# Layer norms of a two-layer graph network: squares and last products moved from VectorE to ScalarE

## The chip, the cores and the metric

The kernel runs on one core of a Trainium2 chip. The metric is device time in microseconds (us), the median of the timed runs. The engines are TensorE (PE in the profile; its weight loads are PEld), VectorE (DVE), ScalarE (ACT), GpSimd (POOL) and SyncE (SP, which here only issues DMAs). Each takes its own instructions in their order, and they wait for one another by semaphores.

## The reference, cut to what matters

Two message-passing layers over 6,250 nodes with 160 features each and 206,250 edges. After each layer the nodes are added to the layer's output and normalised:

```python
def _layernorm(x, axis=-1, eps=1e-05):
    m = jnp.mean(x, axis=axis, keepdims=True)
    v = jnp.var(x, axis=axis, keepdims=True)
    return (x - m) / jnp.sqrt(v + eps)
...
    edge_index = jnp.stack([src, dst])
    x = _layernorm(x + _L0_gnn_ref(x, edge_attr_16, edge_attr_4, ..., edge_index), axis=-1)
    x = _layernorm(x + _L1_gnn_ref(x, src, dst, edge_attr_64, edge_attr_4, ...), axis=-1)
    return x
```

Layer 0 is an attention layer; its output before the norm is twice the node plus two products of the aggregated messages with `Wps` and `Wpv`. Layer 1 is a convolution over the same edges; its output needs products of the normalised nodes (`lin1`, `si`) and of the aggregated messages (`lin2`). The change touches nothing but how `x - m` is squared and how it is divided by the root.

## The kernel before, in words

The nodes stay on the chip in one tile, `nodes`, of 128 partitions x 49 blocks x 160 float32. The stages follow one another, each with its own block of instructions per engine: attention input, attention edges, segment softmax, attention aggregate, attention output, convolution edges, convolution output. The change touches the two output stages, here called A (`attention_output`, from 5053 to 5164.5 us of the span) and B (`conv_output`, from 7493 us to the end). The edge stages in between do not change.

The norm of a chunk of 7 blocks (128 x 1120 elements; in B the last seven blocks are two chunks of 4 and 3) is done by `norm(c, p)`, eight phases p, each one instruction of VectorE that raises the semaphore `phase` and waits for the one before: 0 sums the features, 1 makes the mean, 2 subtracts it, 3 squares, 4 sums the squares, 5 makes the variance, 6 takes the reciprocal of the root (ScalarE makes the root in between, `Sqrt`), 7 multiplies. Each engine runs a loop over steps m, written out by hand, and the phases are spread over these steps. I number the steps of a period from 0, the first step (m a multiple of 7) in which a chunk is complete.

Stage A, step m, with a lag of 14 steps between its two halves. "u" is the update of a block by the attention output, "t" the tables for the convolution, made from normalised nodes:

- TensorE: the two transposes u of block m (L1131, L1132), the two transposes t of block m-14 (L1137, L1138), the product u of block m-1 (L1143, L1144; needs the feature copy of block m-1), the product t of block m-15 (L1151, L1153; needs its feature copy and, since there are two result banks, VectorE's addition t of block m-17).
- ScalarE: feature copy u of block m (L1163), feature copy t of block m-14 (L1169), table copy of block m-15 (`ao_out`, L1177), and in step 3 of a period the root (L1181).
- VectorE: addition u of block m-1 (L1099), then the norm phases (step 0: phases 0 and 1; 1: phase 2; 2: phase 3; 3: phases 4 and 5; 4: phase 6; 5: phase 7), then the addition t of block m-16 (L1120; needs the table copy of ScalarE's step m-1), and in step 3 also `share`, seven instructions of some 2.0 us for a later chunk (L1056 to L1064).

Stage B, step m, with four banks of transposes, four of products and four copies:

- TensorE: three transposes of block m (L1424), three products of block m-1 (L1430 to L1432; need the feature copy of block m-1).
- ScalarE: feature copy of block m (L1441), and in step 4 of a period the root (L1446).
- VectorE: addition of block m-1 (L1401), and the norm (step 0: phases 0 and 1; 1: phase 2; 2: phase 3; 3: phases 4 and 5; 5: phases 6 and 7). SyncE writes a chunk out after its phase 7.

Of the kernel before, what the change touches and what calls it, by code (L numbers as in the profile page):

```python
# [21 lines left out]
ALU = mybir.AluOpType  # L22
ACT = mybir.ActivationFunctionType
# [989 lines left out]
def attention_output(nc, g):  # L1013
# [3 lines left out]
    with ExitStack() as ctx:  # L1017
# [18 lines left out]
        with nc.Block() as block:  # L1036
# [14 lines left out]
            @block.vector  # L1051
            def _(dve):
                def share(c):

                    a, z = SEVENS[c]
                    dve.tensor_scalar(den[:, a:z, :], agg[:, a:z, C:C + H], 1e-16, None, ALU.add).then_inc(shared, 1)  # L1056
                    dve.wait_ge(shared, 3 * c + 1)
                    dve.reciprocal(rden[:, a:z, :], den[:, a:z, :]).then_inc(shared, 1)
                    dve.wait_ge(shared, 3 * c + 2)
                    heads = agg[:, a:z, 0:CS].rearrange("p b (h c) -> p b h c", h=H)  # L1060
                    dve.tensor_tensor(heads, heads, rden[:, a:z, :].unsqueeze(3).to_broadcast([P, 7, H, AS]), ALU.mult)
                    heads = agg[:, a:z, CS:C].rearrange("p b (x h c) -> p b x h c", x=3, h=H)
                    for x in range(3):
                        ins = dve.tensor_tensor(heads[:, :, x, :, :], heads[:, :, x, :, :],  # L1064
                                                rden[:, a:z, :].unsqueeze(3).to_broadcast([P, 7, H, AV]), ALU.mult)
                    ins.then_inc(shared, 1)

                def norm(c, p):

                    a, z = SEVENS[c]  # L1070
                    x, spread = nodes[:, a:z, :], [P, 7, C]
                    if p:
                        dve.wait_ge(phase, 8 * c + p)
                    if p == 0:
                        dve.wait_ge(updated, z)
                        ins = dve.tensor_reduce(mean[:, :], x, AX, ALU.add)
                    elif p == 1:
                        ins = dve.tensor_scalar(mean1[:, :], mean[:, :], 1.0 / C, None, ALU.mult)
                    elif p == 2:
                        ins = dve.tensor_tensor(x, x, mean1[:, :].unsqueeze(2).to_broadcast(spread), ALU.subtract)  # L1080
                    elif p == 3:
                        ins = dve.tensor_tensor(square[:, :, :], x, x, ALU.mult)
                    elif p == 4:
                        ins = dve.tensor_reduce(var[:, :], square[:, :, :], AX, ALU.add)
                    elif p == 5:
                        ins = dve.tensor_scalar(var1[:, :], var[:, :], 1.0 / C, EPS, ALU.mult, ALU.add)
                    elif p == 6:
                        dve.wait_ge(rooted, c + 1)
                        ins = dve.reciprocal(inv[:, :], dev[:, :])
                    else:  # L1090
                        ins = dve.tensor_tensor(x, x, inv[:, :].unsqueeze(2).to_broadcast(spread), ALU.mult)
                    ins.then_inc(phase, 1)

                share(0)
                for m in range(BLOCKS + LAG + 2):
                    b = m - 1
                    if 0 <= b < BLOCKS:
                        dve.wait_ge(u_mapped, b + 1)
                        dve.scalar_tensor_tensor(nodes[:, b, :], nodes[:, b, :], 2.0, bo_u[b % 2][:, 0:C], ALU.mult, ALU.add)\  # L1099
                            .then_inc(updated, 1)  # L1100
                    c, at = (m - 7) // 7, m % 7
                    if 0 <= c < len(SEVENS):
                        if at == 0:
                            norm(c, 0)
                            norm(c, 1)
                        elif at == 1:
                            norm(c, 2)
                        elif at == 2:
                            norm(c, 3)
                        elif at == 3:  # L1110
                            norm(c, 4)
                            norm(c, 5)
                        elif at == 4:
                            norm(c, 6)
                        elif at == 5:
                            norm(c, 7)
                    b = m - LAG - 2
                    if 0 <= b < BLOCKS:
                        dve.wait_ge(tabled, b + 1)
                        dve.tensor_tensor(nodes[:, b, :], nodes[:, b, :], bo_t[b % 2][:, C:2 * C], ALU.add).then_inc(added, 1)  # L1120
                    if at == 3 and m // 7 + 1 < len(SEVENS):
                        share(m // 7 + 1)
# [33 lines left out]
            @block.scalar  # L1156
            def _(act):
                for m in range(BLOCKS + LAG + 1):
                    b = m
                    if b < BLOCKS:  # L1160
                        act.wait_ge(u_turned, b + 1)
                        wait(act, u_mapped, b - 1)
                        act.activation(feat_u[b % 2][:, :, :].rearrange("p i q -> p (i q)"), bt_u[b % 2][0:V3, 0:2 * P], ACT.Copy)\  # L1163
                            .then_inc(u_kept, 1)
                    b = m - LAG
                    if 0 <= b < BLOCKS:
                        act.wait_ge(t_turned, b + 1)
                        wait(act, t_mapped, b - 1)
                        act.activation(feat_t[b % 2][:, :, :].rearrange("p i q -> p (i q)"), bt_t[b % 2][0:V3, 0:2 * P], ACT.Copy)\  # L1169
                            .then_inc(t_kept, 1)  # L1170
                    b = m - LAG - 1
                    if 0 <= b < BLOCKS:
                        c = b // 7
                        act.wait_ge(t_mapped, b + 1)
                        if b % 7 == 0:
                            wait(act, stored[c % 2], 32 * (c // 2))
                        act.activation(out[c % 2][:, b % 7, :], bo_t[b % 2][:, 0:C], ACT.Copy).then_inc(tabled, 1)  # L1177
                    c = (m - 10) // 7
                    if m % 7 == 3 and 0 <= c < len(SEVENS):
                        act.wait_ge(phase, 8 * c + 6)  # L1180
                        act.activation(dev[:, :], var1[:, :], ACT.Sqrt).then_inc(rooted, 1)  # L1181
# [161 lines left out]
def conv_output(nc, g):  # L1343

    w, banks, agg, nodes, io = g["w"], g["banks"], g["agg1"], g["nodes"], g["io"]
    with ExitStack() as ctx:
# [12 lines left out]
        with nc.Block() as block:  # L1359
# [8 lines left out]
            def _(dve):  # L1368
                def norm(c, p):
# [6 lines left out]
                    if p == 0:  # L1376
                        dve.wait_ge(added, z)
                        wait(dve, phase[u], 8 * (c // 2))
                        ins = dve.tensor_reduce(mean[u][:, 0:n], x, AX, ALU.add)  # L1379
                    elif p == 1:  # L1380
                        ins = dve.tensor_scalar(mean1[u][:, 0:n], mean[u][:, 0:n], 1.0 / C, None, ALU.mult)  # L1381
                    elif p == 2:
                        ins = dve.tensor_tensor(x, x, mean1[u][:, 0:n].unsqueeze(2).to_broadcast(spread), ALU.subtract)  # L1383
                    elif p == 3:
                        ins = dve.tensor_tensor(square[u][:, 0:n, :], x, x, ALU.mult)  # L1385
                    elif p == 4:
                        ins = dve.tensor_reduce(var[u][:, 0:n], square[u][:, 0:n, :], AX, ALU.add)  # L1387
                    elif p == 5:
                        ins = dve.tensor_scalar(var1[u][:, 0:n], var[u][:, 0:n], 1.0 / C, EPS, ALU.mult, ALU.add)  # L1389
                    elif p == 6:  # L1390
                        dve.wait_ge(rooted, c + 1)
                        ins = dve.reciprocal(inv[u][:, 0:n], dev[u][:, 0:n])  # L1392
                    else:
                        ins = dve.tensor_tensor(x, x, inv[u][:, 0:n].unsqueeze(2).to_broadcast(spread), ALU.mult)  # L1394
                    ins.then_inc(phase[u], 1)

                for m in range(1, BLOCKS + 7):
# [4 lines left out]
                    for c, (_, z) in enumerate(LATE0):  # L1402
# [2 lines left out]
                            norm(c, 1)  # L1405
                        elif m == z + 1:
                            norm(c, 2)
                        elif m == z + 2:
                            norm(c, 3)
                        elif m == z + 3:  # L1410
                            norm(c, 4)
                            norm(c, 5)
                        elif m == z + 5:
                            norm(c, 6)
                            norm(c, 7)

            @block.tensor
            def _(pe):
# [15 lines left out]

            @block.scalar
            def _(act):
                for m in range(BLOCKS + 6):
                    if m < BLOCKS:
                        act.wait_ge(turned, m + 1)
                        wait(act, mapped, m - 3)  # L1440
                        act.activation(feat[m % 4][:, :, :].rearrange("p i q -> p (i q)"), b_t[m % 4][:, 0:3 * P], ACT.Copy)\  # L1441
                            .then_inc(kept, 1)
                    for c, (_, z) in enumerate(LATE0):
                        if m == z + 4:
                            act.wait_ge(phase[c % 2], 8 * (c // 2) + 6)
                            act.activation(dev[c % 2][:, 0:z - LATE0[c][0]], var1[c % 2][:, 0:z - LATE0[c][0]], ACT.Sqrt).then_inc(rooted, 1)  # L1446
# [117 lines left out]
```

## Time and profile before

| | us |
|---|---|
| median of 3 timed runs | 7580.55 (7576.22 to 7588.29) |
| profiled execution, its time | 7573.3 |
| profiled execution, its span | 7571.5 |
| stage A in the trace | 5053 to 5164.5 |
| stage B in the trace | 7493 to 7569, then the last store |

Times in the trace count from the start of the span. A bracket behind a row, as in [0.85 <-DVE nodes L1120], is the time for which the engine had been idle and what released it. The clock column PEclk is the share of TensorE's full clock that was granted: 1.00 is 2.4 GHz, 0.50 is 1.2 GHz. A row "x2" merges two instructions.

### The profile page before, as it was taken

The page shows a single profiled execution, that of the slowest core. Times are in us where ns is not written, and L with a number is a line of the kernel's source. Part 1 is how long each engine was busy: PE and PEld are TensorE (multiplying, and loading weights), DVE is VectorE, ACT ScalarE, POOL GpSimd, SP SyncE. Part 2 cuts the span into 40 slices and gives each one's busy share as a digit, 9 for nine tenths or more (in the row PEclk, how much of TensorE's full clock was granted, in tenths as well). Part 3 has the DMA queues.
Part 4 walks back from the last instruction along what each step waited for, and adds up shares of the span by engine and source line. Part 5 has one row for each costly group of instructions (what it writes and reads, how often), then busy time and mean ns, then how long its engine had stood idle before and what let it go on. Part 6 is the DMA issues. An engine that isn't in the chain of part 4 may idle for free. (4 is left out here: it accounts for less than half of the span.)

```text
span 7571.5 us, 205027 instructions
## 1 busy us (share of the span) xinstructions
PE 6843.4 (90%) x48227; PEld 5791.5 (76%) x48227; DVE 7331.3 (97%) x18161; ACT 5297.0 (70%) x18642; POOL 5371.1 (71%) x5500
## 2 busy tenths in 40 slices
PE   5999999999999999999999759987999999999998
PEld 4888888888888888888888758885666666666666
DVE  6999999999999999999999889998999999999998
ACT  3777777777777777777777534436888888888885
POOL 4777777777777777777777436655777777777773
PEclk7999999999999999999999979999999999999999
DMA  4444444444444444444444348753333333333332
GB/s 126 111 113 114 113 114 112 114 112 113 114 112 114 112 114 113 113 113 112 114 112 113 93 143 241 242 164 80 95 96 95 95 95 96 95 95 95 95 96 66
DMA packets 873837, 865.74 MB, mean 114 GB/s; under 512 B 472096, under 2 KB 681376, under 8 KB 873248
## 3 DMA queue, kind: packets, MB, share of 16 engines
q0 software_dynamic: 241920, 413.20, 21.6%
q1 hardware_dynamic: 631264, 447.63, 20.9%
q10 hardware_dynamic: 576, 4.01, 0.1%
q8 instruction: 33, 0.54, 0.0%
q14 instruction: 44, 0.36, 0.0%
HBM read 715.80 MB, written 148.44 MB: 114 GB/s over the span
## 5 line engine op out<-in xcount | busy, mean ns | idle before, releaser
L1240 POOL DMA_INDIRECT agg<-tab_conv,ce_idx x1808 | 1756.3, 971 | 652.7 <-issue 550.2
L475 POOL DMA_INDIRECT ae_from_dst<-tab_dst,ae_idx x1616 | 1635.7, 1012 | 492.3 <-issue 492.3
L471 POOL DMA_INDIRECT ae_from_src<-tab_src,ae_idx x1616 | 1533.8, 949 | 561.3 <-issue 492.1
L1334 PE MATMUL psum<-ce_prod,ce_plain 128*128 128x384 f32 x3616 | 1551.0, 511 | 3.9 <-ACT ce_prod L1310 3.9
L1310 ACT ACTIVATE ce_prod<-ce_raw,ce_y 128x64 f32<-128x64 f32 x5424 | 1465.2, 333 | 0.0
L1336 PEld LDWEIGHTS psum<-ce_prod,ce_plain 128*128 128x128 f32 x3616 | 688.1, 190 | 480.0 <-issue 2.3
L711 ACT ACTIVATE ae_first_t<-psum 128x512 f32<-128x512 f32 (+1 forms) x1212 | 732.2, 604 | 436.6 <-PE psum L616 436.1
L1308 ACT ACTIVATE ce_prod<-ce_raw,ce_y 128x160 f32<-128x160 f32 x1808 | 753.3, 417 | 401.5 <-DVE ce_raw L1259 401.5
L636 PE MATMUL psum<-pack_sb,ae_first_t 128*128 128x200 f32 x3232 | 839.9, 342 | 3.7 <-ACT ae_mapped L724 3.7
L616 PE MATMUL psum<-pack_sb,ae_first 128*128 128x128 f32 (+1 forms) x4848 | 746.4, 277 | 0.0
L625 PE MATMUL psum<-pack_sb,ae_second 128*128 128x128 f32 x3232 | 507.0, 279 | 234.0 <-DVE ae_second L577 208.4
L947 POOL TENSOR_TENSOR ag_exval<-ag_val,ag_wide 128x384 f32<-128x384 f32 x452 | 413.4, 915 | 371.9 <-ACT ag_exval L965 201.0
L1324 PE MATMUL psum<-pack_sb,agg 64*128 64x224 f32 x3616 | 467.3, 376 | 208.2 <-DVE ce_prod L1298 201.1
L1336 PE MATMUL psum<-ce_prod,ce_plain 128*128 128x96 f32 x3616 | 647.0, 261 | 0.0
L1334 PEld LDWEIGHTS psum<-ce_prod,ce_plain 128*128 128x128 f32 x3616 | 547.1, 191 | 129.8 <-issue 129.8
L616 PEld LDWEIGHTS psum<-pack_sb,ae_first 128*128 128x128 f32 (+1 forms) x4848 | 540.6, 141 | 112.7 <-ACT ae_first_t L711 100.9
L1007 PE MATMUL psum<-ag_exval,ag_hot 128*128 128x164 f32 x3616 | 568.8, 312 | 57.1 <-DVE agg L995 43.2
L625 PEld LDWEIGHTS psum<-pack_sb,ae_second 128*128 128x128 f32 x3232 | 361.1, 144 | 333.9 <-issue 292.8
L1263 DVE TENSOR_TENSOR ce_outer<-agg,ce_y 128x1152 f32<-128x1152 f32 x452 | 607.9, 1345 | 0.0
L761 ACT ACTIVATE ae_second<-agg,ae_y_mid 128x192 f32<-128x192 f32 x1616 | 599.4, 449 | 0.0
L1007 PEld LDWEIGHTS psum<-ag_exval,ag_hot 128*128 128x128 f32 x3616 | 512.5, 190 | 113.4 <-DVE agg L995 62.9
L637 PEld LDWEIGHTS psum<-pack_sb,ae_first_t 128*128 128x128 f32 x3232 | 588.0, 191 | 0.0
(220 smaller groups left out, 18357.0 us busy)
## 6 DMA issues: line engine op xcount, KB each, us to landing
ag_val<-h_dram SPq DMA_DIRECT2D x452, 320.0 KB, 3.3
h_dram<-ae_hout SPq DMA_DIRECT2D x404, 320.0 KB, 2.7
agg<-in_query SPq DMA_DIRECT2D x452, 128.0 KB
ae_rin<-in_rin SPq DMA_DIRECT2D x404, 128.0 KB
agg<-tab_conv,ce_idx POOLq DMA_INDIRECT x1808
ae_from_src<-tab_src,ae_idx POOLq DMA_INDIRECT x1616
ae_from_dst<-tab_dst,ae_idx POOLq DMA_INDIRECT x1616
ce_y<-in_ey SPq DMA_DIRECT2D x452, 20.0 KB
```

The source lines that it names most:

```text
L471: pool.indirect_dma_start(from_src[t.slot4][:, k, :], None, g["tab_src"], bass.IndirectOffsetOnAxis(ap=idx[t.slot4][:, k:k + 1], axis=0))\
L475: pool.indirect_dma_start(from_dst[t.slot4][:, k, :], None, g["tab_dst"], bass.IndirectOffsetOnAxis(ap=idx[t.slot4][:, 4 + k:5 + k], axis=0))\
L616: ins = pe.transpose(b_t[(b + 1) % 2][0:rows, P * k:P * k + P], first[t.slot][:, k, lo:lo + rows], w("ident"))
L625: ins = pe.transpose(b_t[b % 2][:, P * k:P * k + P], what, w("ident"))
L636: pe.matmul(b_m[:, i, 0:200], first_t[0][:, edges(2 * half + i)], w("m1_0"), start=True, stop=False)
L711: act.activation(first_t[b][0:rows, :], b_t[(b + 1) % 2][0:rows, :], ACT.Copy).then_inc(kept, 1)
L1007: ins = pe.matmul(banks[t.slot4][:, 0:W], hot[t.slot4][:, k, :], exval[t.slot4][:, k, :], start=(k == 0), stop=(k == 3))
L1240: pool.indirect_dma_start(node[t.slot8][:, k, :], None, g["tab_conv"], bass.IndirectOffsetOnAxis(ap=idx[t.slot8][:, k:k + 1], axis=0))\
L1308: act.activation(prod[t.slot][:, k, 0:160], raw[t.slot][:, k, 0:160], ACT.Identity, scale=y[t.slot8][:, k, 0:1])
L1310: ins = act.activation(prod[t.slot][:, k, 192 + 96 * x:256 + 96 * x], raw[t.slot][:, k, 160:WW], ACT.Identity, scale=y[t.slot8][:, k, x + ...
L1334: pe.matmul(b_a[t.slot4], plain[t.slot4][:, k, :], prod[t.slot][:, k, 96:480], start=(k == 0), stop=False, skip_group_check=True)
L1336: ins = pe.matmul(b_a[t.slot4][:, 96:384].rearrange("p (x c) -> p x c", x=3)[:, :, CS:96], plain[t.slot4][:, k, :], prod[t.slot][:, k, 0:9 ...
```

## The change

In both stages phases 3 and 7 leave VectorE. Phase 3 becomes one `Square` of ScalarE over the whole chunk, issued at the end of its step 2. Phase 7 becomes one `Identity` with the scale taken from a column of `inv` per block, so seven for a chunk, issued at the end of ScalarE's step 5 in A and its step 6 in B; the last of the seven raises `phase`. Each is preceded by a wait for the phase before it. In A they stand after the table copy of that step, in B after the feature copy. The order of everything else is as it was.

```diff
                     elif p == 2:
                         ins = dve.tensor_tensor(x, x, mean1[:, :].unsqueeze(2).to_broadcast(spread), ALU.subtract)
-                    elif p == 3:
-                        ins = dve.tensor_tensor(square[:, :, :], x, x, ALU.mult)
...
-                    elif p == 6:
+                    else:
                         dve.wait_ge(rooted, c + 1)
                         ins = dve.reciprocal(inv[:, :], dev[:, :])
-                    else:
-                        ins = dve.tensor_tensor(x, x, inv[:, :].unsqueeze(2).to_broadcast(spread), ALU.mult)
                     ins.then_inc(phase, 1)
...
-                        elif at == 2:
-                            norm(c, 3)
...
-                        elif at == 5:
-                            norm(c, 7)
...
                         act.activation(out[c % 2][:, b % 7, :], bo_t[b % 2][:, 0:C], ACT.Copy).then_inc(tabled, 1)
-                    c = (m - 10) // 7
+                    c = (m - 7) // 7
+                    if m % 7 == 2 and 0 <= c < len(SEVENS):
+                        act.wait_ge(phase, 8 * c + 3)
+                        act.activation(square[:, :, :], nodes[:, 7 * c:7 * c + 7, :], ACT.Square).then_inc(phase, 1)
+                    if m % 7 == 5 and 0 <= c < len(SEVENS):
+                        act.wait_ge(phase, 8 * c + 7)
+                        for i in range(7):
+                            ins = act.activation(nodes[:, 7 * c + i, :], nodes[:, 7 * c + i, :], ACT.Identity, scale=inv[:, i:i + 1])
+                        ins.then_inc(phase, 1)
...
-                        elif m == z + 2:
-                            norm(c, 3)
...
-                            norm(c, 7)
...
-                for m in range(BLOCKS + 6):
+                for m in range(BLOCKS + 7):
...
+                    for c, (a, z) in enumerate(LATE0):
+                        if m == z + 2:
+                            act.wait_ge(phase[c % 2], 8 * (c // 2) + 3)
+                            act.activation(square[c % 2][:, 0:z - a, :], nodes[:, a:z, :], ACT.Square).then_inc(phase[c % 2], 1)
+                        if m == z + 6:
+                            act.wait_ge(phase[c % 2], 8 * (c // 2) + 7)
+                            for b in range(a, z):
+                                ins = act.activation(nodes[:, b, :], nodes[:, b, :], ACT.Identity, scale=inv[c % 2][:, b - a:b - a + 1])
+                            ins.then_inc(phase[c % 2], 1)
```

## Rows read from the trace of the kernel before

**Rows 1.** The page, part 1: busy time of each engine, share of the span, instructions.

```profile
PE 6843.4 (90%) x48227; PEld 5791.5 (76%) x48227; DVE 7331.3 (97%) x18161; ACT 5297.0 (70%) x18642; POOL 5371.1 (71%) x5500
```

**Rows 2.** Busy time by stretches: stretch, length, engines (instructions), PEclk, DMA share, GB/s.

```profile
5079.36:5094.08 14.72, 13.04 (x83) 12.18 (x82) 11.72 (x26) 6.44 (x21) 0.00 (x0) 0.81 0.08 24
5094.08:5107.76 13.68, 11.31 (x86) 10.24 (x84) 12.09 (x28) 6.28 (x22) 0.00 (x0) 1.00 0.14 43
5147.94:5164.50 16.56, 12.46 (x84) 10.07 (x81) 11.33 (x24) 8.67 (x29) 0.00 (x0) 1.00 0.23 71
...
7532.63:7542.00 9.37, 8.62 (x68) 8.38 (x66) 8.60 (x15) 3.44 (x9) 0.00 (x0) 0.84 0.02 8
```

**Rows 3.** Timeline of DVE in one period of A: start, duration, engine, line, operation, [idle before].

```profile
5094.08 1.32 DVE L1076 TENSOR_REDUCE ao_mean<-nodes 128x7 f32<-128x1120 f32 x1
...
5097.90 1.32 DVE L1082 TENSOR_TENSOR ao_square<-nodes 128x1120 f32<-128x1120 f32 x1
...
5099.59 1.31 DVE L1084 TENSOR_REDUCE ao_var<-ao_square 128x7 f32<-128x1120 f32 x1
...
5101.02 0.31 DVE L1120 TENSOR_TENSOR nodes<-nodes,psum 128x160 f32<-128x160 f32 x1
...
5107.40 0.32 DVE L1099 SCALAR_TENSOR_TENSOR nodes<-nodes,psum 128x160 f32<-128x160 f32 x1 [1.14 <-PE psum L1144]
```

**Rows 4.** Timeline of PE in the same period of A, and behind the last chunk.

```profile
5101.48 0.46 PE L1151 MATMUL psum<-pack_sb,ao_feat_t 96*128 96x128 f32 x2 [0.24 <-DVE nodes L1120]
...
5106.78 0.33 PE L1143 MATMUL psum<-pack_sb,ao_feat_u 96*128 96x64 f32 x2
...
5157.24 0.39 PE L1151 MATMUL psum<-pack_sb,ao_feat_t 96*128 96x128 f32 x2
```

**Rows 5.** Timeline of ACT in the same period of A.

```profile
5098.49 0.30 ACT L1177 ACTIVATE ao_out<-psum 128x160 f32<-128x160 f32 x1 [0.82 <-PE psum L1153]
...
5101.15 0.21 ACT L1181 ACTIVATE ao_dev<-ao_var 128x7 f32<-128x7 f32 x1 [0.43 <-DVE ao_var L1086]
...
5104.85 0.30 ACT L1177 ACTIVATE ao_out<-psum 128x160 f32<-128x160 f32 x1 [1.68 <-PE psum L1153]
5105.07 0.38 ACT L1163 ACTIVATE ao_feat_u<-psum 96x256 f32<-96x256 f32 x1
```

**Rows 6.** Groups of instructions by line, ACT in B: count, busy us, mean ns, idle before.

```profile
L1441 ACT ACTIVATE co_feat<-psum 128x384 f32<-128x384 f32 x49 | 23.2, 488 | 34.0 <-PE psum L1424 34.0
```

**Rows 7.** Timeline of ACT in the convolution: activations scaled by a column, back to back.

```profile
5178.92 0.43 ACT L1308 ACTIVATE ce_prod<-ce_raw,ce_y 128x160 f32<-128x160 f32 x1 [14.87 <-DVE ce_raw L1259]
5179.25 0.81 ACT L1310 ACTIVATE ce_prod<-ce_raw,ce_y 128x64 f32<-128x64 f32 x3
```

**Rows 8.** Timeline of ACT early in A, where PEclk is 0.50.

```profile
5082.21 0.38 ACT L1163 ACTIVATE ao_feat_u<-psum 96x256 f32<-96x256 f32 x1
...
5084.98 0.38 ACT L1163 ACTIVATE ao_feat_u<-psum 96x256 f32<-96x256 f32 x1
```

**Rows 9.** Timeline of PE in B: two steps before and two after its gap.

```profile
7495.10 0.50 PE L1424 MATMUL psum<-pack_sb,agg 128*128 128x128 f32 x3
...
7496.05 0.50 PE L1424 MATMUL psum<-pack_sb,agg 128*128 128x128 f32 x3
...
7508.14 0.54 PE L1430 MATMUL psum<-pack_sb,co_feat 128*128 128x96 f32 x2 [2.09 <-ACT co_feat L1441]
...
7509.27 0.85 PE L1424 MATMUL psum<-pack_sb,agg 128*128 128x128 f32 x3
...
7511.09 0.85 PE L1424 MATMUL psum<-pack_sb,agg 128*128 128x128 f32 x3
```

**Rows 10.** Timeline of DVE in B: the subtractions (phase 2) of the first and sixth chunk.

```profile
7503.02 1.31 DVE L1383 TENSOR_TENSOR nodes<-nodes,co_mean 128x1120 f32<-128x1120 f32 x1
...
7553.70 1.31 DVE L1383 TENSOR_TENSOR nodes<-nodes,co_mean 128x1120 f32<-128x1120 f32 x1
```

**Rows 11.** Groups of instructions by line, ACT in A: its one table load.

```profile
L1181 ACT ACT_TABLE_LOAD x1 | 1.3, 1283 | 0.0
```

More of the change, by code:

```diff
@@ L1383, in norm @@
                         ins = dve.tensor_tensor(x, x, mean1[u][:, 0:n].unsqueeze(2).to_broadcast(spread), ALU.subtract)
-                    elif p == 3:
-                        ins = dve.tensor_tensor(square[u][:, 0:n, :], x, x, ALU.mult)
                     elif p == 4:
@@ L1389, in norm @@
                         ins = dve.tensor_scalar(var1[u][:, 0:n], var[u][:, 0:n], 1.0 / C, EPS, ALU.mult, ALU.add)
-                    elif p == 6:
+                    else:
                         dve.wait_ge(rooted, c + 1)
                         ins = dve.reciprocal(inv[u][:, 0:n], dev[u][:, 0:n])
-                    else:
-                        ins = dve.tensor_tensor(x, x, inv[u][:, 0:n].unsqueeze(2).to_broadcast(spread), ALU.mult)
                     ins.then_inc(phase[u], 1)
@@ L1442, in _ @@
                             .then_inc(kept, 1)
-                    for c, (_, z) in enumerate(LATE0):
+                    for c, (a, z) in enumerate(LATE0):
[7 more added lines that the diff above has]
+                            ins.then_inc(phase[c % 2], 1)
                         if m == z + 4:
```

## The prediction

> **What bounds the kernel now.** I read the busy times first: VectorE is busy for 97% of the span, ScalarE for 70% [rows 1]. That average belongs to the edge stages, which this change leaves alone. So I read only the two output stages, by stretches: in a steady period of A (the seven steps of a chunk, 13.68 us) TensorE is busy for 11.31, VectorE for 12.09 and ScalarE for 6.28 [rows 2]. VectorE is the fullest, but the timelines show that the loop is tight elsewhere too: TensorE waits for VectorE's addition t, 0.24 us here and in other steps up to 0.9 [rows 4], VectorE waits 1.14 for TensorE [rows 3], and ScalarE waits for both [rows 5]. In B the chain of waits runs from VectorE's phase 5 to the root on ScalarE, to the feature copy behind it, to TensorE, which had been idle for 2.09 us [rows 9]. The question is therefore not how much VectorE loses but what stands behind the new instructions in ScalarE's order.
>
> **What is removed and added.** For each chunk VectorE loses two instructions of 1.32 us [rows 3]; back to back they start 1.24 apart, so 2.5 us a period. ScalarE gets a Square over 1120 elements. No Square is in the trace. Its copies take 0.30 us for 160 elements and 0.38 for 256 [rows 5], 0.488 for 384 [rows 6]: 0.83 ns an element over the whole stretch, 0.90 over its last part, so 1.10 to 1.16 us; I take 1.12. It also gets seven scaled Identities of 160 elements. The same form takes 0.41 to 0.43 us and the next starts 0.33 behind it [rows 7]; I take 0.32 each, 2.24 for seven (2.2 to 3.0, if they don't overlap).
>
> The Trainium skill ("ScalarE: Activation LUTs", section "Rules for kernel authors") says of multiplications to use VectorE and not ScalarE. The rows agree for the last product (2.24 us against 1.32) and not for the square (1.12 against 1.32); by that rule alone both moves would cost, by the rows only one does.
>
> **A, a steady period.** I count from the transposes u of step 0, which lie 1.41 us ahead of phase 0 at 5094.08, so at 5092.67 [rows 3]; S(k) is the start of step k on TensorE, which takes 1.44 us when nothing waits.
>
> - Steps 0 to 2 hold no moved work: as before, ScalarE's table copy of step 2 starts at 5.82 (5098.49 less 5092.67) [rows 5]. Behind it comes the Square, from 6.04 to 7.16. Phase 2 has ended long before, so it waits for nothing.
> - Phase 4 started at 6.92 (5099.59) [rows 3]; now it waits for the Square, 7.20. The chain phase 4, phase 5, addition t (0.15 us later the product t, [rows 3, 4]) is VectorE's bound on TensorE in step 3 to 4, so the 1.24 us freed in front of it buy nothing: S(5) moves from 9.43 to 9.69. What VectorE gained is lost in waiting for the Square, by 0.26 us.
> - Then `share`, 2.0 us, holds VectorE until 10.88; addition t of step 4 ends at 11.49, S(6) is 12.24 (11.98 before), and ScalarE's table copy of step 5 starts at 12.46 (12.18 before) [rows 5].
> - Behind that copy come the seven Identities, 12.68 to 14.92. The reciprocal is ready at 11.3, so no wait for it. Queued behind them is the feature copy u of step 6, which stood right behind the table copy (5105.07, 12.40) [rows 5] and now ends at 15.3. TensorE's product u of the next period's step 0 needs it; it started at 14.11 (5106.78) [rows 4] and now starts at 15.4. TensorE can run one step ahead of ScalarE and no further, which covers 1.0 us of the 2.24; the rest shows. VectorE's addition u of that step and phase 0 of the next chunk follow it.
>
> So a period grows by 0.26 and about 1.0, taken as 1.3: 13.68 to 15.0. VectorE's freed 1.32 in step 5 is no gain either, since it only waited there for TensorE.
>
> **A, the sum.** Chunks 2 to 4: 3 x 1.3. Chunk 1, half of it at TensorE's low clock (0.81 in that stretch [rows 2], where a step takes 2.77 us, 5082.21 to 5084.98 [rows 8], and covers the Square): 1.0. Chunk 5, whose period has no `share`: 1.0. Chunk 0: the Square ends 0.4 before the old square did, the products cost: 0.4 net. Chunk 6 has only the t half. Phase 0 is at 5147.94 [rows 2]; the Square goes behind a table copy and ends 5.5 us after it, phase 4 is 1.0 later than before, the Identities end 11.6 after it, and the product t behind them starts at 12.0 where it started at 9.3 (5157.24) [rows 4]: 2.7. Nothing follows in A that could win this back; the last store and stage B's loads wait for it. Sum: 3.9 + 1.0 + 1.0 + 0.4 + 2.7 = 9.0 us. Ends: 5 (Square 1.10, half of each stall hidden) to 14 (Identities at 0.42).
>
> **B.** I count from phase 2 (subtraction). Before, ScalarE waited for phase 5 at its step 4 with all copies ahead done. Now it takes the Square right behind phase 2, 1.35 to 2.47, phase 4 starts 2.51 (before, 2.93), so the root comes 0.4 earlier. But the feature copies of steps 3 and 4 now stand behind the Square and those of the next period's steps 0 and 1 behind the Identities. With TensorE at full clock (a step 0.95 us, 7495.10 to 7496.05 [rows 9]) the Identities end at 7.6, the next copy at 8.1, the addition of step 1 follows at 9.1 and the next phase 2 at 9.3. At the low clock (a step 1.82, 7509.27 to 7511.09 [rows 9]) the same chain gives 11.85. Between the first and sixth phase 2 lie 50.68 us [rows 10], 10.14 a period; new, 5 x 9.31 = 46.6 to 5 x 11.85 = 59.3, so -4.1 to +8.6. Which clock? The old period had one gap of TensorE of some 2.1 us, followed by steps at the low clock from 7508.14 to past 7511.09 [rows 9], and one period whose gap was short took only 9.37 [rows 2]; the new one has two gaps of 1.45. I take half of the time at either level: 10.6 a period, +2.2. The tail, from phase 5 of the sixth chunk to the end, took 11 us as a chain of VectorE's phases; followed through with the new order it takes the same within 0.5 us, since the Square is shorter and the products (2.24, 1.28, 0.96 us for 7, 4 and 3 blocks) longer.
>
> **Sum.** 9.0 + 2.2 = 11.2 us. On the profiled execution, 7573.3 us (span 7571.5, 1.8 around it), 7584.5. This execution lies 7.25 below the median of the runs shown, 7580.55; on that median it is 7592, +0.15%.
>
> **Rivals.**
>
> - *ScalarE's work is covered and VectorE's relief counts.* For: ScalarE is idle for over half of A [rows 2]. Then a steady period loses the 2.5 us, A some 7 x 2.5 = 17.4, B 4.1: 7559. Against: it decides on whether the seven Identities together take under 1.0 us, the time that TensorE runs ahead; the rows say 2.24.
> - *TensorE's clock falls in A.* The gaps grow from 0.9 us at most to 1.3, with 1.1 twice before. Steps at 2.77 in place of 1.44 make a period 19.4 in place of 15.0, five of them 22 us; for half to all of that 7603 to 7614. For: B's gaps of 2.1 were followed by 1.2 GHz [rows 9]. Against: gaps of 0.9 were not (clock 1.00 [rows 2]).
> - *Tables.* One table load is in A, 1.28 us [rows 11]. If Square and Sqrt lie in different tables, each chunk has two: the Square's delays phase 4 by 1.28 in A (7 x 1.28 = 9.0), the root's is mostly hidden in a wait of 0.8 (7 x 0.45 = 3.2), in B both are hidden: +12 on the forecast, 7604. The Trainium skill ("ScalarE: Activation LUTs", section "Table sets: the hidden batching unit") says that cheap functions are in every set, by which there is no such load; the trace shows it for Copy and Identity only.
> - *The stalls are hidden after all:* TensorE's waits absorb most, net within 5 us of before, 7581.
>
> **How the numbers follow.** A measurement of this kernel tells 0.2%, 15.2 us, from no change. The forecast has 0.55 (0.45 within, 0.10 beyond on the slow side), no net effect 0.15, lower clock 0.15, tables 0.07, relief 0.08 (0.05 of it beyond 0.2%). Faster 0.05, same 0.63, slower 0.32. The range leaves out most of the relief and of the full clock loss: 7577 to 7610.
>
> **What would show it.** Square near 1.12 us, seven Identities in 2.3; in A phase 4 released by ScalarE's Square; TensorE's product u waiting some 1.3 us for the feature copy once a period; phase 0 to phase 0 at 15.0; stage A longer by 9; B within 4 shorter and 9 longer, with two gaps of TensorE a period. Wrong if the period of A gets shorter, if table loads appear for each chunk, or if PEclk in A falls below 1.00 beyond its first 30 us.

## The result, and the profile after

The changed kernel takes 7595.97 us (median of 20 runs, 7590.39 to 7605.53) where the kernel before takes 7580.31 (20 runs, 7569.98 to 7588.29): ratio 1.0022, 95% interval 1.0016 to 1.0029, so 12 to 22 us slower, 15.7 by the medians. In the later comparison on another chip it was 1.0026 (1.0016 to 1.0036). The loss is real and it is at the bound of 0.2%. One execution of those behind the numbers below, of `fill_all`, took 16686.53 us in the slow state and is left out of its ratio.

The profiled execution took 7602.05 us, span 7600.2. The page, part 1:

```profile
PE 6864.1 (90%) x48227; PEld 5809.0 (76%) x48227; DVE 7308.2 (96%) x18131; ACT 5346.7 (70%) x18755; POOL 5380.6 (71%) x5500
```

Beside [rows 1] VectorE lost 23 us of work and ScalarE gained 50. Neither says anything about the time. The two profiled spans differ by 28.7 us, and the stages say where. Stage A runs from the start of the memset on GpSimd to VectorE's last addition; B here from VectorE's last addition of the convolution to the end of the span.

| us, profiled executions | before | after | difference |
|---|---|---|---|
| up to A | 5053.4 | 5057.8 | +4.5 |
| A | 111.0 | 132.7 | +21.7 |
| convolution edges | 2328.0 | 2332.2 | +4.2 |
| B | 79.1 | 77.4 | -1.7 |

The first and third rows are scatter of unchanged code: over all fourteen profiles of this study A began between 5045.9 and 5057.8 us and the convolution edges took 2319.6 to 2332.2. So A is where the time went. Here are its periods, by stretches (stretch, length, busy time and instructions of PE, PEld, DVE, ACT and POOL, PEclk, DMA share, GB/s), from phase 0 to phase 0 of chunks 1 to 2, 2 to 3 and 5 to 6, and what follows chunk 6's phase 0:

```profile
5084.36:5100.57 16.21, 14.39 (x82) 13.49 (x81) 9.35 (x24) 9.42 (x29) 0.00 (x0) 0.71 0.07 22
5100.57:5117.77 17.20, 15.38 (x86) 14.36 (x86) 9.89 (x27) 9.66 (x30) 0.00 (x0) 0.70 0.11 35
...
5152.17:5167.96 15.79, 13.88 (x85) 12.79 (x85) 7.95 (x21) 9.32 (x29) 0.00 (x0) 0.78 0.12 38
5167.96:5190.55 22.59, 17.44 (x84) 14.72 (x81) 9.13 (x22) 11.98 (x37) 0.00 (x0) 0.70 0.17 52
```

Against the steady period of [rows 2], the same 86 matmuls are in it, but they keep TensorE busy for 15.38 us and not 11.31, because the granted clock is 0.70 and not 1.00. Three such periods of 17.20 followed one another. VectorE is down from 12.09 to 9.89, which shortens nothing here. Chunk by chunk the 21.7 us are: up to the first phase 0 +0.9, period of chunk 0 -0.4, chunk 1 +1.5, chunks 2 to 4 +3.5 each, chunk 5 +3.0, chunk 6 and the rest +6.1.

The new instructions, in the view of one line's instructions (count, minimum, median and maximum duration in ns):

```profile
L1173 ACT ACTIVATE ao_square<-nodes x7: 1127/1128/1137, 5075.0 to 5173.0; 128x1120 f32<-128x1120 f32 x7
L1177 ACT ACTIVATE nodes<-nodes,ao_inv x49: 411/415/428, 5080.1 to 5181.1; 128x160 f32<-128x160 f32 x49
```

TensorE's timeline shows where the clock falls:

```profile
5126.19 0.46 PE L1143 MATMUL psum<-pack_sb,ao_feat_t 96*128 96x128 f32 x2 [0.92 <-DVE nodes L1112]
...
5128.74 0.77 PE L1143 MATMUL psum<-pack_sb,ao_feat_t 96*128 96x128 f32 x2 [0.90 <-DVE nodes L1112]
```

These are the products t of steps 4 and 5 (L1151 in the kernel before). TensorE waits 0.92 and 0.90 us for VectorE's addition t; the same pair of instructions takes 0.46 us at the first and 0.77 at the second, so the clock has fallen to 1.2 GHz in between. The steps behind it start 2.77 us apart, at 5129.94, 5132.72 and 5135.49. In these slow steps the seven products on ScalarE are hidden. ScalarE's timeline:

```profile
5130.39 2.33 ACT L1177 ACTIVATE nodes<-nodes,ao_inv 128x160 f32<-128x160 f32 x7
5132.62 0.36 ACT L1155 ACTIVATE ao_feat_u<-psum 96x256 f32<-96x256 f32 x1
```

TensorE waits for none of it in these steps, since it is still busy with its own work. Nowhere is a table loaded again: A has its one load as before, B none.

### The profile page after: what moved, and what is told of

Same layout as the page of the kernel before. It is cut to its first block and busy times, and to the rows that moved or that the text cites. A ratio compares the mean times of both kernels' runs of the same rounds, so it can differ in the third digit from the quotient of the medians.

```text
span 7600.2 us, 205110 instructions
## 1 busy us (share of the span) xinstructions
PE 6864.1 (90%) x48227; PEld 5809.0 (76%) x48227; DVE 7308.2 (96%) x18131; ACT 5346.7 (70%) x18755; POOL 5380.6 (71%) x5500
```

## The experiments

My theory after the result: the order of ScalarE's work costs what I had worked out (a period of 15.0 in place of 13.68), and on top of that the longer gaps let TensorE's clock fall. The rivals were that the order alone makes the 17.2, that ScalarE's load as such is the cost, and that the difference is scatter of the edge stages. All ratios are against the kernel before on the same chip.

**The two stages apart.** `a_only` and `b_only` each hold the change in one stage and the old code in the other.

> The change in stage A alone, B as before. Theory (the loss is made in A, two thirds of it because TensorE's clock falls there): A 128 to 133 us against 111, a period of 17.2 with granted clock 0.72, time 15 to 22 us above before, all of the change's loss. Rival (A costs only the order of ScalarE's work, 9 us, and the rest of the difference is scatter of the edge stages): period 15.0, A 120, time +9.

> The change in stage B alone, A as before. Theory: B is 1 to 2 us shorter than before, so the time is within 3 us of before. Rival (B loses too): 3 us or more above before.

Measured: `a_only` 7587.36 against 7568.16, ratio 1.0026 (1.0016 to 1.0037); A 131.5 us, periods 16.4, 17.2, 17.2. `b_only` ratio 0.9996 (0.9987 to 1.0005), A 111.5. The whole loss is A's, and the rival that it is scatter falls. That B gains is not shown: its five periods were all 10.3 us.

**The two parts of A apart.** B is as before in both.

```diff
 a_square: as the changed kernel in A, but
-                    if m % 7 == 5 and 0 <= c < len(SEVENS):
-                        act.wait_ge(phase, 8 * c + 7)
-                        ...
+                        elif at == 5:
+                            norm(c, 7)
 a_products: as the changed kernel in A, but
-                    if m % 7 == 2 and 0 <= c < len(SEVENS):
-                        act.wait_ge(phase, 8 * c + 3)
-                        ...
+                        elif at == 2:
+                            norm(c, 3)
```

> In A the square alone on ScalarE, products back on VectorE, B as before. Theory 1 (the products in one lump of 2.33 us start the loss and the fall of the clock): clock 1.00 in the steady periods, period 13.9 (13.68 + 0.26), A 112 to 113, time within 3 us of before. Theory 2 (the pair of stalls of 0.9 us at the product t behind the late phase 4 and behind share lets the clock fall, products or not): clock near 0.72 in the steady periods, period 16 to 17, A 125 or more, time +12 or more.

> In A the products alone on ScalarE, the square back on VectorE, B as before. Theory 1: the stall of 1.3 us at the product u appears once a period, period 14.7 at clock 1.00 or 16 to 17 at a fallen clock, A 118 to 130, time +7 to +18. Theory 2: clock stays at 1.00, period 14.7, A 118, time +7.

Measured: the square alone 1.0003 (0.9994 to 1.0012), A 118.0; the products alone 1.0009 (1.0000 to 1.0018), A 121.8; both 1.0026. By stretches, two periods of `a_square` and then one of `a_products`:

```profile
5098.69:5112.63 13.94, 11.17 (x86) 10.18 (x84) 11.04 (x27) 7.17 (x23) 0.00 (x0) 1.00 0.14 42
5112.63:5127.97 15.34, 12.62 (x86) 11.54 (x84) 11.04 (x28) 7.44 (x23) 0.00 (x0) 0.89 0.13 40
```

```profile
5111.88:5126.57 14.69, 11.41 (x86) 10.13 (x84) 10.86 (x27) 8.31 (x29) 0.00 (x0) 1.00 0.13 41
```

At full clock the square costs 0.26 us a period and the products 1.0, each what the prediction had. One of the four periods of `a_square` had a clock of 0.89 and took 1.4 more; in it stands the same pair of stalls, 0.92 and 0.90, but it stands in the period before too. So neither of my two theories holds alone: in the steady periods either part leaves the clock near 1.00, with a fall now and then behind the square's pair of stalls; the two together bring it down in most periods. The same is seen without a trace: over the whole execution the granted clock was 0.978 in four of the eleven executions of `a_square`, 0.979 to 0.981 in those of `a_products`, and 0.980 to 0.982 in the thirty of the kernel before on that chip. How much TensorE stands still in a period does not decide by itself. Period less busy time is 2.4 us before [rows 2], 2.8 in `a_square` and 3.3 in `a_products`, and the clock of the last stayed at 1.00; what `a_square` and the changed kernel share is the two stalls close together.

At full clock I had expected an A of 112 to 113 us for `a_square` and of 118 for `a_products`. Both are longer, in good part by what follows chunk 6's phase 0: 19.7 us at clock 0.74 in `a_square`, 21.0 at 0.76 in `a_products`, where the kernel before took 16.5 at 1.00. In `b_only`, whose A is the old code, that stretch had 0.81 and took 18.0, so a part of the loss there is not the change's.

The releaser of the products' stall was not the one I had named. In the timeline of `a_products`:

```profile
5125.23 0.31 PE L1133 MATMUL psum<-pack_sb,nodes 128*96 128x128 f32 x1 [0.96 <-ACT nodes L1178]
```

TensorE waits, for 0.96 us, for the products themselves: step 0 of the next period transposes the first block of this very chunk (the lag of 14 steps ends there). The feature copy u, which I had named, comes some 0.3 us later and just in time for the product u. Both conditions stand behind the same seven activations, so the price was right and the wait was another.

**The clock held up.** Eight idle transposes, whose results nothing reads, are put ahead of the product u in steps 0, 4 and 5:

```diff
-                        pe.wait_ge(u_kept, b + 1)
                         wait(pe, updated, b - 1)
+                        if m % 7 in (0, 4, 5) and 14 <= m < 49:
+                            for _ in range(8):
+                                pe.transpose(bo_u[b % 2][:, 384:512], w("ident"), w("ident"))
+                        pe.wait_ge(u_kept, b + 1)
```

> The changed kernel with eight more transposes on TensorE in steps 0, 4 and 5 of a period of A, ahead of its product u; nothing reads what they write. They lie in the three gaps of 0.9 to 1.3 us in which TensorE waits for ScalarE or VectorE, 0.9 us each at full clock. Theory (the gaps let the clock fall, and the fallen clock is what takes the period from 15.0 to 17.2): clock 0.95 to 1.00 in the steady periods, period 15.0 to 15.4 although TensorE has more to do, A 119 to 124 us, time 8 to 13 us below the changed kernel. Rival (the period of 17.2 comes from the order of the work, the clock is a by-product): period 17.2 or more, A 133 or more.

One period, by stretches:

```profile
5099.55:5115.28 15.73, 13.72 (x110) 12.66 (x108) 9.90 (x27) 9.21 (x30) 0.00 (x0) 1.00 0.13 38
```

In TensorE's timeline, the one gap of the three that they do not fill:

```profile
5113.17 0.31 PE L1129 MATMUL psum<-pack_sb,nodes 128*96 128x128 f32 x1 [0.96 <-ACT nodes L1180]
```

With 110 matmuls in a period and not 86, the period is 15.73, 1.47 shorter than 17.20, at clock 1.00. The rival that the order alone makes 17.2 falls. The stalls of 0.92 and 0.90 are gone. The wait for the products is not: it lies at the transposes t of step 0, and the eight added ones stand behind it, from 5113.43 until the product u at 5114.30. That fits the 15.73, 0.3 above the most I expected. So the clock stayed at 1.00 with the stall of 0.96 still there, and the one of 0.85 behind phases 0 and 1, and only the pair closed. This points at the pair, as `a_products` does; whether the added work around it matters too is not separated. A is 127.4, not 119 to 124: behind chunk 6, where nothing was filled, the clock was 0.67 (5160 to 5180) and that part took 23.1 us (22.6 in the changed kernel). The time, ratio 1.0023 (1.0014 to 1.0032), is no better than the changed kernel's 1.0026 within the intervals: the filling gives back part of what it wins.

**The changed kernel again.**

> The changed kernel once more, as the yardstick of this chip and for a second look at A. Theory: A 130 to 133 us again, period 17.2 in most of its steady periods, time 14 to 22 us above before. If the low clock of A were chance, one would see periods of 15.0 and A near 120.

Measured: ratio 1.0026 (1.0016 to 1.0036), A 128.6, +17.6. The expectation missed in size for the stage: A is below 130, and no period was at 17.2. By stretches, chunks 2 to 3, 3 to 4 and 4 to 5:

```profile
5098.84:5115.07 16.23, 13.50 (x85) 12.44 (x83) 9.82 (x26) 9.38 (x30) 0.00 (x0) 0.82 0.12 37
5115.07:5130.23 15.16, 12.04 (x87) 10.72 (x87) 9.85 (x27) 9.29 (x30) 0.00 (x0) 0.97 0.13 39
5130.23:5146.68 16.45, 13.73 (x85) 12.65 (x83) 9.82 (x27) 9.38 (x30) 0.00 (x0) 0.80 0.12 35
```

This is the clearest view of the case. The same code took 15.16 at clock 0.97, 16.2 to 16.5 at 0.80 to 0.82, and in the first profile 17.20 at 0.70. The order of the work makes about 15.0 (13.68 with 0.26 and 1.0 added; no whole period of the changed kernel ran at 1.00), the clock the rest, and how far it falls differs from execution to execution. The unprofiled executions show the same: of the first twenty of the changed kernel, the six with a granted clock of 0.981 over the whole took 7590.39 to 7596.65 us, the five with 0.978 took 7597.24 to 7605.53, and the profiled one, 7602.05, is of the latter.

**The same work on ScalarE in another order.** `a_spread` (A alone) issues the square ahead of the table copy and one product in each step, where ScalarE had been waiting for TensorE; `inv` gets two buffers, and TensorE waits for each block (`ready`):

```diff
+                    if m % 7 == 2 and 0 <= c < len(SEVENS):
+                        act.wait_ge(phase, 7 * c + 3)
+                        act.activation(square[:, :, :], nodes[:, 7 * c:7 * c + 7, :], ACT.Square).then_inc(phase, 1)
+                    b = m - 12
+                    if 0 <= b < BLOCKS:
+                        act.wait_ge(phase, 7 * (b // 7) + 7)
+                        act.activation(nodes[:, b, :], nodes[:, b, :], ACT.Identity, scale=inv[b // 7 % 2][:, b % 7:b % 7 + 1]).then_inc(ready, 1)
                     b = m - LAG - 1
 a_spread_share: also
-                    if at == 3 and m // 7 + 1 < len(SEVENS):
+                    if at == 5 and m // 7 + 1 < len(SEVENS):
                         share(m // 7 + 1)
```

> A alone, B as before. ScalarE does the same square and products as in the change, but the square ahead of the table copy of step 2 and the products one in a step (block j in step j+12), in time in which ScalarE waited for TensorE; inv has two buffers. Theory (not the amount of work on ScalarE costs, but what is queued behind it): the stall at the product u is gone, phase 4 no longer waits for the square, period 13.5 at clock 1.00, A 109 to 112, time within 3 us of before. Rival (ScalarE's own load is the cost): period 14.5 or more, time +6 or more.

> As a_spread, and the 2.0 us of share moved from step 3 to step 5 of VectorE, where the last product was. Theory: the relief of VectorE can be used once share no longer stands behind phase 4 and 5; period 12.4 to 12.8, A 102 to 106, time 5 to 9 us below before. Rival (TensorE and ScalarE fill the period, VectorE's order is worth nothing): period 13.4 or more, time within 3 us of before.

Measured: 1.0001 (0.9992 to 1.0010) and 0.9992 (0.9983 to 1.0001). One steady period of each, by stretches:

```profile
5109.81:5123.23 13.42, 10.90 (x86) 10.10 (x84) 9.72 (x27) 9.38 (x30) 0.00 (x0) 1.00 0.14 45
```

```profile
5100.10:5113.25 13.15, 10.87 (x86) 9.97 (x84) 9.71 (x26) 9.35 (x30) 0.00 (x0) 1.00 0.15 45
```

ScalarE is busy for 9.38 us, as in the changed kernel, and the period is 13.42, shorter than before the change. So ScalarE's load was not the cost; that rival falls. Its clock still falls in some executions: over the whole it was 0.979 in three of eleven and 0.977 in one, which took 7588.31 us. VectorE's 2.5 freed microseconds are worth 0.26 us a period here and 0.53 with `share` moved, where I had expected 0.9 to 1.3; that expectation missed. The stalls of TensorE that stay are 0.85 us behind phases 0 and 1, 0.72 behind phases 4 and 5, and one for `share`: 0.90 in `a_spread` at the product t, 0.65 in `a_spread_share` at the transposes u that read its result.

**B.** `best` puts `a_spread_share` together with products one a step in B (chunks 0 to 4; chunk 5 as in the changed kernel, the last two chunks wholly on VectorE). `b_fill` is the kernel before with sixteen idle transposes in B's gap of 2.1 us.

```diff
 best, stage B:
+                        if c < 5 and z + 6 <= m < z + 13:
+                            b = a + m - z - 6
+                            act.wait_ge(phase[c % 2], 8 * (c // 2) + 7)
+                            ins = act.activation(nodes[:, b, :], nodes[:, b, :], ACT.Identity, scale=inv[c % 2][:, b - a:b - a + 1])
 b_fill, stage B:
-                        pe.wait_ge(kept, b + 1)
                         wait(pe, added, b - 3)
+                        if b % 7 == 5 and b > 7:
+                            for _ in range(16):
+                                pe.transpose(b_o[b % 4][:, 384:512], w("ident"), w("ident"))
+                        pe.wait_ge(kept, b + 1)
```

> a_spread_share in A, and in B the square as in the change for the six full chunks, the products one a step behind the feature copy for the first five chunks and the last two chunks wholly on VectorE. Theory: B's copies are held back for 0.3 us at a time and no longer 2.2, period of B 8.8 to 9.4, B 4 us shorter, time 9 to 13 us below before. Rival: B's period stays at 10.0 to 10.3 since it is set by the clock and the wait for the root; then the same as a_spread_share.

> The kernel before, and in B sixteen more transposes in TensorE's gap of 2.1 us in front of the product that waits for the root (nothing reads them). Theory (B's period is 9.0 at full clock and 10.3 where the gap lets the clock fall, whatever VectorE has to do): clock 1.00 in B, period 9.0 to 9.2 in all five, time 4 to 7 us below before. Rival (VectorE's phases set the period): period stays near 10.1, time unchanged.

Measured: `best` 0.9996 (0.9987 to 1.0005), all five periods of B 10.33, where 8.8 to 9.4 were expected; the rival held. `b_fill` 0.9993 (0.9984 to 1.0002), all five periods 9.01 or 9.02. Here is one period of B by stretches in `b_fill`, in `b_only`, and in the changed kernel:

```profile
7508.78:7517.80 9.02, 8.67 (x82) 8.43 (x81) 8.49 (x16) 3.43 (x9) 0.00 (x0) 1.00 0.16 64
```

```profile
7523.36:7533.69 10.33, 8.67 (x65) 8.34 (x64) 6.20 (x14) 6.58 (x17) 0.00 (x0) 0.83 0.14 57
```

```profile
7571.45:7580.87 9.42, 7.19 (x63) 6.71 (x63) 6.47 (x13) 6.43 (x17) 0.00 (x0) 1.00 0.16 63
```

VectorE has 8.49 us to do in the first and 6.20 in the second, and the second is the slower: in B the clock of TensorE decides, not VectorE. The old B shows it without any filling, in two neighbouring periods of `a_only`:

```profile
7550.07:7559.09 9.02, 6.93 (x65) 6.69 (x64) 8.50 (x17) 3.42 (x8) 0.00 (x0) 1.00 0.16 65
7559.09:7569.41 10.32, 8.23 (x63) 7.99 (x61) 8.57 (x16) 3.35 (x8) 0.00 (x0) 0.83 0.15 57
```

Like against like, then: at clock 1.00 a period is 9.01 with the old B and 9.42 with the changed one, so the change costs 0.4 us a period; at 0.83 to 0.84 the old B takes 9.8 to 10.4, the changed one 10.3. The changed B ran 11 of its 20 periods at 1.00 (from phase 2 to phase 2, in four profiles), the old one without filling 6 of 30 (in six), so its loss of 0.4 may be made up by a clock that falls less often; no run separates this from scatter. In the four profiles with the changed B, it took 79.4, 77.4, 75.6 and 74.8 us (`b_only`, after, `warm`, `after_again`); in the six profiles with the old B and no filling, 75.3 to 79.1. The difference is inside the scatter that the clock makes.

**Towards a faster kernel.** `fill_all` is `a_spread_share` with the filling of `b_fill`, and with idle transposes also at A's start (24 in step 0, ahead of its transposes, 4 in each of the next thirteen steps). `final` is the same without those at A's start.

> a_spread_share in A with more transposes on TensorE ahead of the first product and in the first fourteen steps, and B as in b_fill. Theory: A starts at full clock, its first two periods fall from 12.8 and 14.7 to some 12.5 and 13.2, A 104 to 107, B 4 to 7 us shorter; time 10 to 15 us below before. Rival (the start is bound by VectorE and the memset on GpSimd): A stays at 108 to 109, time 6 to 9 us below before.

> a_spread_share in A without any filling, and B as in b_fill. Theory: A 108 to 109 us (111 before), B's period 9.0 at full clock (10.1 before); together 5 to 8 us below before, ratio 0.9990 to 0.9993, which five rounds may just tell from no change. Rival (the filling of the first steps, not the rest, decided fill_all): no other result than fill_all, ratio 0.9991.

`fill_all` missed for A: 114.8 us, where 104 to 107 were expected. Up to the first phase 0 the clock was 1.00, but in the next period it was 0.52, where the added transposes take twice as long: 17.93 us. Its ratio is 0.9991 (0.9983 to 1.0000). `final` has A 108.0 and all five of B's periods 9.01 or 9.02, as expected, yet its ratio is 0.9997 (0.9988 to 1.0006): the 5 to 8 us that its stages win are not told from no change by 11 runs. No version here is shown to be faster than the kernel before. Against the changed kernel's 1.0022 and 1.0026 all of them (`a_spread`, `a_spread_share`, `best`, `b_fill`, `fill_all`, `final`) are the better, with intervals that end at 1.0010 at the most.

## Why the prediction was right or wrong

It forecast 7592, +11.2 us on the median shown, and a chance of 0.63 for a difference within 0.2%; measured +15.7, just beyond it, inside the range. The distance of 4.5 us is smaller than the errors in the parts, and that is luck in part. Point by point:

- *Prices of the new instructions.* Square 1.12, measured 1.128; an Identity 0.415 and seven in 2.33, forecast 2.24 from one start to the next plus 0.09 at the end. Held. One rate beside them is misread: over the last part of the copies the rows give 0.84 ns an element, (0.488 - 0.38) us over 128, and not 0.90.
- *Square in A, +0.26 a period.* `a_square` at full clock 13.94 against 13.68. Held. The rule of the Trainium skill cited beside it ("ScalarE: Activation LUTs", section "Rules for kernel authors"), to leave multiplications to VectorE, gives VectorE's speed per element in bf16 as its reason. Here, in float32, the Square was the shorter on ScalarE (1.128 us against 1.32) and the seven products the longer (2.33 against 1.32). Length did not decide: the shorter Square cost time as well, because it stands late in ScalarE's order, and in `a_spread` the longer Identities cost none.
- *Products in A, +1.0.* `a_products` 14.69. The price held, the named wait did not: it was the transposes t, waiting 0.96 us for the products, and not the product u, waiting 1.3 for the copy behind them.
- *A at full clock, 9.0 us.* This is the step that failed. A took 17.6 and 21.7 us more in two profiles of the same code. The sum was made at clock 1.00 for the steady periods, with the fall of the clock as a rival of 0.15, argued away because single gaps of 0.9 had not been followed by 1.2 GHz. The new order puts two of 0.9 close together, and clock 0.70 to 0.97 came of it. By the prediction's own sign (PEclk in A below 1.00 beyond its first 30 us) it was wrong here, while the two terms of a steady period held at full clock. The rival had the mechanism, but blamed the growth of one gap to 1.3, and its price for a half fall, 11 us, was near the 8.6 to 12.7 beyond the 9.0 that came. Term by term, the steady periods of chunks 2 to 4 were forecast at 3.9 and measured 10.6 and 6.8; chunk 6 and the rest at 2.7, measured 6.1 and 7.2, at clock 0.70 and 0.64 in that stretch against 1.00 before. How much of the latter is order and how much clock is not separated, since no profile has the changed A at 1.00 there.
- *B, +2.2 (-4.1 to +8.6).* The period at full clock, 9.31, measured 9.42. The period at low clock, 11.85, never came; periods at a mixed clock of 0.83 were 10.3, where the old B took 9.8 to 10.4. The 10.14 against which both were set was itself such a mixture: at full clock the old B takes 9.01, so the low end of the forecast was no gain of the order but one of the clock. Averages over the profiles give -0.9 (76.8 against 77.7), unresolved. The term was too high by some 3 us, in the other direction than A's error.
- *Tables.* No load was added; Square and Sqrt run behind one load. The statement cited from the Trainium skill ("ScalarE: Activation LUTs", section "Table sets: the hidden batching unit"), that cheap functions are in every set, agrees with this for Square beside Sqrt; other sets were not tried.
- *Relief of VectorE.* The rival was right that it could be had, by an order that hides ScalarE's work, and wrong in its size: 0.26 to 0.53 us a period, not 2.5.

A was too low by some 9 to 13 us in the profiles and B too high by some 3, which would make the change +17 to +21, not +15.7. The rest is at least in part that the first profiled execution had one of the lowest clocks of the twenty (0.978; the others 0.978 to 0.981), so that A's 21.7 lies at the upper end; how the stages of the unprofiled executions share the time is not known.

## What to carry to other kernels

Here the order of an engine's work cost time and its load did not. Before moving work to an engine that is half idle, name what is queued behind the new instruction and how far the other engines can run ahead, and put the work into the place where that engine waits anyway. Seven activations in a lump cost 1.0 us a period; the same seven spread over seven steps, with the square ahead of the copy, left the period 0.26 shorter than before the change. And a stall of TensorE can have two prices, its own length and the clock that follows: look for stalls that come to stand close together before taking the full clock for granted, and compare two versions only at the same granted clock.

## What the runs showed of the hardware

Two stalls of TensorE of 0.92 and 0.90 us with 1.6 us of work between them were followed by 1.2 GHz in three periods of the changed kernel in a row, and in `a_square` in one period (clock 0.89) and not in the one before it (1.00). The 86 matmuls of a period took from 11.2 to 15.4 us of TensorE's busy time. The changed B, one code, had a gap of 1.66 us in a period at clock 0.83 (`b_only`) and two of 1.28 and 0.96 in a period at 1.00 (the changed kernel); in the old B a gap of 2.09 stands in the period of `a_only` at 1.00 shown above (it ends at 7555.20), so the length of one gap does not tell the clock. With idle transposes in the gap (B) or in two of the four gaps (A), the clock was 1.00 in every steady period where they were tried; in B that took 1.1 us off the average period of the kernel before.
